# One operator of a fused image network: two sums of a tile by an accumulating DMA, and the convolution's groups shifted to straddle two tiles

## The chip, the cores and the metric

The kernel runs on 8 cores of one Trainium2 chip. Each core works on 2 of the 16 images and exchanges nothing with the others. The metric is the device time of the slowest core in microseconds. Three runs of the kernel before gave 1626.96, 1629.51 and 1633.19 us, median 1629.51.

## The reference

Two layers on x of 16 x 64 x 192 x 192 float32. Each layer is made of one kind of operator, called `ddf` here, three in all per image:

```python
s = conv1x1(x, Ws) + bs               # 9 maps per pixel, normalised over the 9 taps
g = mean of x over the image          # -> two small products -> cf, 9 factors per channel
out = sum over t of patch_t(x) * cf[:, :, t] * s[:, t]      # t: the 9 taps of a 3x3 window

layer 0:  a = leaky(ddf0(x));  y = x + conv3x3(a, Wc) + bc
layer 1:  out = y + ddf2(relu(ddf1(y)))
```

So per image there is ddf0, a dense 3x3 convolution from 64 to 64 channels, ddf1 and ddf2.

## The kernel before, in words

**Tiles.** The 128 partitions hold 64 channels of the upper and of the lower half of the image. A tile is 4 rows of each half, 128 x 768 float32; an operator has 24 tiles (`TILES`). For each tile nine positions are run, one per tap; `step` in each engine's block is one tile.

**One position.** TensorE copies the normalised map of the tap to 64 channels (`spread_filter`, line 1218, into one of two PSUM buffers `spread`). VectorE multiplies patch, factor and map in one instruction (line 1054), and writes the product to a slot of `prod` in SBUF. TensorE may refill a `spread` buffer only when VectorE has read it: the copy of position k waits for the product of position k-2.

**Sums.** The nine products of a tile of ddf0 are added in SBUF. In most tiles VectorE adds two pairs (`gather`, line 949: the product of tap 1 or 3 is left in PSUM and added to that of tap 0 or 2), and GpSimd does the other six sums (line 570), in the order of `ADDS_OWN`; `TOTAL` is the buffer `prod[:, i % 2]`. In every third tile (`LIGHT`: 5, 8, 11, 14, 17, 20) VectorE adds one pair and GpSimd does seven sums (`ADDS_LIGHT`). A slot is written again only when GpSimd has read it (`freed`, the semaphore `sum_step`). A gather occupies its PSUM buffer, so the copy two positions later waits for it too (`pair_ready`).

**After the sums.** ScalarE makes the leaky result of tile i-1 during tile i (`leaky`, line 677). SyncE then sends it with four DMAs (`pair_rows`, line 428) into `img_b` in the layout for the convolution.

**Convolution.** It runs beside the tiles, one group of output rows per tile, in twelve pieces (`convolve`, line 1261): six `ROW_PAIR` pieces of 4 TensorE instructions and six `HALF_ROWS` pieces of 4. `CONV_AT` says at which position of a tile each piece stands; `CONV_AT_SPLIT` does for the first tile of ddf1. Groups run during tiles 3 to 23 of ddf0 and 0 to 2 (`EARLY`) of ddf1. A group's even and odd rows are two PSUM banks of `acc`. VectorE adds each to the image (`conv_store`, line 962): the even one at position 7 of the tile (`EVEN_STORE`), the odd one at position 1 of the next (`ODD_STORE`). A group may start only when the result rows it needs have landed (`paired`) and the bank has been read (`even_stored`, `conv_stored`).

**The normalised maps** of tile i+2 are made during tile i by a chain over three engines: `variance` (TensorE, position 1), four ScalarE instructions, `normalise` (VectorE, line 854, position 3), then three roundings on ScalarE with `take_high` (TensorE, position 5) after the first and `take_middle` (position 7) after the second, a store to HBM and two loads. On ScalarE the leaky result of tile i-1 stands between the first and the second rounding. `filt` for tile i+3 stands at position 6.

**Order.** Every engine's program is written out by hand and runs in order; semaphores join them.

**First tile of ddf1.** Its factors depend on all of ddf0 (`SPLIT_ORDER`): six products are made without the factor and scaled later by ScalarE, and taps 1 and 3 come last, behind the computation of the factors.

## Time and profile before

| | us |
|---|---|
| median of three runs | 1629.51 |
| the profiled execution | 1629.89 |
| its span, first to last instruction, slowest core (core 2) | 1628.0 |
| spans of the eight cores | 1622.2 to 1628.0 |
| mean granted TensorE clock of the cores | 0.970 to 0.975 |

```
PE    busy 1431.9 (88%)
DVE   busy 1494.3 (92%)
POOL  busy 1401.2 (86%)
ACT   busy  599.5 (37%)
```

PE is TensorE, DVE is VectorE, ACT is ScalarE, POOL is GpSimd; SPq is the DMA queue of SyncE. "L570" is line 570 of the kernel. A busy share is an average over the whole span; what sets the length of a stage is read from the order in time of each engine in that stage. A row of a timeline gives the start, the duration, the instruction, how many such stand in a row (x12), and in brackets how long the engine was idle before it and whose result ended that. A duration runs until the result is written; the next instruction may start a little earlier, so the distance from one start to the next (the pitch) is shorter than the duration.

### The profile page before, as it was taken

The numbers are of one execution on the slowest core, as the hardware profiler recorded it, in microseconds if no ns is written. First come the engines' busy times: TensorE is split into PE (matmuls) and PEld (weight loads), VectorE is DVE, ScalarE is ACT, GpSimd is POOL, SyncE is SP. The second block draws the span as 40 slices with busy tenths as digits, with TensorE's granted clock in tenths as the row PEclk, the third lists the DMA queues.
The fourth block names the chain that finished last, engine by engine and source line by source line (L and its number), as shares of the span: only waits on it lengthen the run. The fifth ranks groups of instructions, "written<-read, shape, count | busy, mean of one in ns | idle before, by whom it ended". The sixth has DMA issues, their size and how long they took to land.

```text
span 1628.0 us, 23888 instructions; the slowest of 8 cores (1622.2 to 1628.0 us)
## 1 busy us (share of the span) xinstructions
PE 1431.9 (88%) x8002; PEld 509.1 (31%) x8011; DVE 1494.3 (92%) x1834; ACT 599.5 (37%) x1664; POOL 1401.2 (86%) x790
## 2 busy tenths in 40 slices
PE   2689999988999989989888999998899998998997
PEld 1122222223333333333332222222333333333332
DVE  3599999998999988999999999999999998899996
ACT  3433333343443424444433333333333433333331
POOL 0299999979999967999889999997999996799997
PEclk9899999998999989999999999999899999899999
DMA  9522222221222234656422222222222212233332
GB/s 171 103 60 49 57 52 52 58 54 52 62 78 64 75 84 123 159 152 154 135 72 47 60 49 57 52 50 54 64 63 62 80 63 70 87 101 101 104 101 76
DMA packets 150043, 130.57 MB, mean 80 GB/s; under 512 B 44130, under 2 KB 137442, under 8 KB 149922
## 3 DMA queue, kind: packets, MB, share of 16 engines
q1 hardware_dynamic: 149922, 129.05, 30.7%
q8 instruction: 64, 1.05, 0.3%
q14 instruction: 57, 0.47, 0.1%
HBM read 50.75 MB, written 58.98 MB: 67 GB/s over the span
## 4 chain that ended last, share of the span: by engine, by line
PE 38%; DVE 28%; issue 14%; POOL 14%; DMA 2%; SPq 2%; ACT 1%; POOLq 0%; DVEq 0%; ACTq 0%
PE acc L1186 17%; POOL prod L570 14%; DVE prod L1054 13%; PE spread L1218 10%; PE acc L1261 7%; DVE spread L1054 4%; DVE acc L1054 4%; DVE prod L949 3%; DVE img_a L962 1%; DMA img_a<-in_x 1%; DVE prod L1081 1%; PE p_chain L1146 1%; SPq L384 1%; PE p_chain L1154 1%; PE p_norm L1167 1%
## 5 line engine op out<-in xcount | busy, mean ns | idle before, releaser
L570 POOL TENSOR_TENSOR prod<-prod 128x768 f32<-128x768 f32 x782 | 1400.4, 1818 | 220.1 <-DVE prod L1054 94.1
L1054 DVE SCALAR_TENSOR_TENSOR prod<-img_a,cf,spread 128x768 f32<-128x768 f32 x705 | 691.9, 1011 | 44.9 <-PE spread L1218 33.5
L1218 PE MATMUL spread<-filters,wcopy 54*128 54x384 bf16 x2592 | 444.1, 338 | 134.4 <-DVE prod L1054 53.8
L1186 PE MATMUL acc<-prod,ident 128*128 128x384 f32 x1080 | 505.9, 553 | 5.5 <-DVE acc L1054 4.1
L1261 PE MATMUL acc<-img_b,wconv 128*64 128x384 f32 (+3 forms) x2400 | 367.0, 496 | 2.7 <-DMA img_b<-result 2.5
L1054 DVE SCALAR_TENSOR_TENSOR prod<-img_b,cf,spread 128x768 f32<-128x768 f32 x336 | 327.9, 1011 | 17.0 <-PE spread L1218 10.2
L1218 PEld LDWEIGHTS spread<-filters,wcopy 54*128 54x128 bf16 x2592 | 130.7, 93 | 678.9 <-issue 371.9
L1186 PEld LDWEIGHTS acc<-prod,ident 128*128 128x128 f32 x1080 | 166.4, 193 | 104.3 <-issue 93.4
L617 ACT ACTIVATE parts<-p_norm 128x192 bf16<-128x192 f32 x144 | 47.7, 331 | 284.2 <-PE p_norm L1167 284.2
L597 ACT ACTIVATE rstd<-p_chain,masks 128x192 f32<-128x192 f32 x144 | 60.8, 422 | 244.5 <-PE p_chain L1154 244.5
L1261 PEld LDWEIGHTS acc<-img_b,wconv 128*64 128x64 f32 (+1 forms) x2400 | 98.8, 134 | 88.1 <-issue 85.2
L612 ACT ACTIVATE parts<-p_norm 128x192 bf16<-128x192 f32 x144 | 47.7, 331 | 208.2 <-DVE p_norm L854 202.9
L1054 DVE SCALAR_TENSOR_TENSOR spread<-img_a,cf,spread 128x768 f32<-128x768 f32 x96 | 97.8, 1019 | 2.8 <-PE spread L1218 2.7
L1154 PE MATMUL p_chain<-squares,wvar 128*128 128x192 f32 x288 | 89.0, 392 | 12.5 <-ACT squares L588 12.5
L622 ACT ACTIVATE parts<-p_norm 128x192 bf16<-128x192 f32 x144 | 47.0, 326 | 104.5 <-PE p_norm L1174 104.5
L949 DVE TENSOR_TENSOR prod<-prod,spread 128x768 f32<-128x768 f32 x90 | 85.2, 947 | 0.2
L602 ACT ACTIVATE rstd<-rstd,masks 128x192 f32<-128x192 f32 x144 | 65.7, 456 | 4.7
L1154 PEld LDWEIGHTS p_chain<-squares,wvar 128*128 128x128 f32 x288 | 45.3, 196 | 60.8 <-issue 44.2
L854 DVE SCALAR_TENSOR_TENSOR p_norm<-p_chain,bcol,rstd 128x192 f32<-128x192 f32 x144 | 60.7, 422 | 3.7 <-ACT rstd L604 3.7
L655 ACT ACTIVATE result<-acc 128x768 f32<-128x768 f32 x48 | 39.0, 812 | 66.7 <-PE acc L1186 66.7
L588 ACT ACTIVATE squares<-p_chain,bcol 128x192 f32<-128x192 f32 x144 | 60.6, 421 | 3.6 <-PE p_chain L1146 3.6
L962 DVE SCALAR_TENSOR_TENSOR img_a<-acc,bconv,img_a 128x384 f32<-128x384 f32 (+1 forms) x100 | 59.3, 597 | 0.0
(97 smaller groups left out, 816.7 us busy)
## 6 DMA issues: line engine op xcount, KB each, us to landing
parts_dram<-parts SPq DMA_DIRECT2D x144, 144.0 KB, 1.8
img_b<-result SPq DMA_DIRECT2D x192, 96.0 KB, 2.2
y_dram<-img_a SPq DMA_DIRECT2D x48, 384.0 KB, 2.7
kept<-y_dram SPq DMA_DIRECT2D x48, 384.0 KB, 3.6
result_dram<-result SPq DMA_DIRECT2D x96, 192.0 KB, 3.6
img_a<-in_x SPq DMA_DIRECT2D x44, 384.0 KB, 7.6
filters<-parts_dram SPq DMA_DIRECT2D x288, 40.5 KB
img_a<-in_x SPq DMA_DIRECT2D x4, 432.0 KB, 6.9
```

Source lines behind the costliest of these rows:

```text
L570: nc.gpsimd.tensor_tensor(out=dst, in0=dst, in1=prod[:, slots[tap], :], op=ALU.add).then_inc(sum_step, 1)
L588: nc.scalar.activation(squares[:], p_filt, ACT.Square, bias=bcol[:, ddf:ddf + 1]).then_inc(squares_ready, 1)
L597: nc.scalar.activation(rstd[:], p_var, ACT.Ln, bias=masks[:, 3:4]).then_inc(inv_step, 1)
L602: nc.scalar.activation(rstd[:], rstd[:], ACT.Ln, bias=masks[:, 2:3]).then_inc(inv_step, 1)
L854: nc.vector.scalar_tensor_tensor(out=normed, in0=p_filt, scalar=bcol[:, ddf:ddf + 1], in1=rstd[:], op0=ALU.add, op1=ALU.mult).then_inc(nor ...
L949: nc.vector.tensor_tensor(out=flat(dst), in0=flat(prod[:, slot, :]), in1=psum_rows(spread[buf]), op=ALU.add).then_inc(pair_ready, 1)
L962: op = nc.vector.scalar_tensor_tensor(out=y, in0=part, scalar=bconv[:, 0:1], in1=y, op0=ALU.add, op1=ALU.add)
L1054: nc.vector.scalar_tensor_tensor(out=dst, in0=patch, scalar=cf[:, min(ddf, 1), tap:tap + 1], in1=psum_rows(spread[buf]), op0=ALU.mult, op1 ...
L1154: nc.tensor.matmul(p_var, lhsT=wvar[:], rhs=squares[:], start=True, stop=True).then_inc(var_ready, 1)
L1186: return nc.tensor.matmul(psum_rows(acc, 2 * chunk, 2), lhsT=ident[:], rhs=flat(prod[:, slot, chunk * CHUNK:(chunk + 1) * CHUNK]), start=F ...
L1218: mm = nc.tensor.matmul(psum_rows(spread[(par + pos) % 2], 2 * chunk, 2), lhsT=wcopy[c, tap, :], rhs=flat(filters[c, par, :]), start=True, ...
L1261: mm = nc.tensor.matmul(psum_rows(acc[m], 2 * odd + j, count), lhsT=weights, rhs=rows(img_b[rows_in], at, count, v), start=piece in OPENS ...
```

## The change

In tiles 3 to 22 of ddf0 (`folds`) the products of taps 0 and 1 stay in SBUF, and one DMA issued by GpSimd (`fold`) adds both of them to the products of taps 2 and 3: `prod[:, 4:6] += prod[:, 2:4]`, 128 x 1536 float32. VectorE's only gather of the tile is at tap 5. GpSimd does five sums. The fold of tile i+1 is issued by GpSimd ahead of its last sum of tile i, once the first four products of tile i+1 are there. GpSimd's sum of tap 2 waits for the fold (`folded`), and so does VectorE's first product of the next tile. `prod` has ten slots instead of nine. The distinction of light tiles is gone, and so is the separate table for the first tile of ddf1. The pieces of a group stand at positions 4 to 8 of a tile and 0 to 3 of the next; the even rows are stored at position 2 and the odd rows at position 5 of the next tile. In all other tiles the sums stay as they were.

```diff
--- before.py
+++ after.py
@@ -64,7 +64,6 @@
 PAIRED = (1, 3)
 TOTAL = None
 ADDS_OWN = ((TOTAL, 3), (5, 4), (TOTAL, 6), (5, 7), (TOTAL, 8), (TOTAL, 5))
-ADDS_LIGHT = ((TOTAL, 2), (TOTAL, 3), (5, 4), (TOTAL, 6), (5, 7), (TOTAL, 8), (TOTAL, 5))
 ADDS_SHARED = ((TOTAL, 1), (5, 2), (TOTAL, 3), (5, 4), (TOTAL, 5))
 ADDS_SPLIT = ((8, 4), (TOTAL, 3), (7, 6), (8, 5), (TOTAL, 7), (TOTAL, 8))
 ADDS_LAST = ((TOTAL, 1), (5, 2), (TOTAL, 3))
@@ -72,8 +71,9 @@
 SCALED = (4, 8, 6, 7, 5)
 SLOTS = {1: 2, 2: 3, 3: 4, 4: 5, 5: 6, 6: 7, 7: 8}
 SLOTS_0 = {0: 2, 2: 3, 3: 3, 4: 4, 5: 5, 6: 6, 7: 7, 8: 8}
-SLOTS_LIGHT = {**SLOTS_0, 3: 2}
-LIGHT = tuple(i for i in range(3, TILES - 2) if i % 3 == 2)
+ADDS_FOLD = ((TOTAL, 6), (TOTAL, 2), (TOTAL, 3), (TOTAL, 7), (TOTAL, 8))
+SLOTS_FOLD = {0: 2, 1: 3, 2: 4, 3: 5, 4: 6, 6: 7, 7: 8, 8: 9}
+FOLD_FIRST, FOLD_LAST = 3, TILES - 2
 START = 14
 EARLY = 3
 SPLITS = ((0, 0), (1, 0))
@@ -94,16 +94,12 @@
 OPENS = ((ROW_PAIR, 0, 0), (HALF_ROWS, 0, 1))
 CLOSES = ((HALF_ROWS, 2, 0), (ROW_PAIR, 2, 1))
 
-CONV_AT = {1: ((ROW_PAIR, 0, 0), (ROW_PAIR, 1, 0)), 2: ((ROW_PAIR, 2, 0),),
-           3: ((HALF_ROWS, 0, 0), (HALF_ROWS, 0, 1)), 4: ((HALF_ROWS, 1, 0), (HALF_ROWS, 1, 1)),
-           5: ((HALF_ROWS, 2, 0), (HALF_ROWS, 2, 1)), 6: ((ROW_PAIR, 0, 1),), 7: ((ROW_PAIR, 1, 1),),
-           8: ((ROW_PAIR, 2, 1),)}
-CONV_AT_SPLIT = {1: ((ROW_PAIR, 0, 0),), 2: ((ROW_PAIR, 1, 0), (ROW_PAIR, 2, 0)),
-                 4: ((HALF_ROWS, 0, 0), (HALF_ROWS, 0, 1), (HALF_ROWS, 1, 0), (HALF_ROWS, 1, 1)),
-                 5: ((HALF_ROWS, 2, 0), (HALF_ROWS, 2, 1)), 7: ((ROW_PAIR, 0, 1), (ROW_PAIR, 1, 1)),
-                 8: ((ROW_PAIR, 2, 1),)}
-EVEN_STORE = (0, 7)
-ODD_STORE = (1, 1)
+CONV_AT = {4: ((ROW_PAIR, 0, 0),), 5: ((ROW_PAIR, 1, 0),), 6: ((ROW_PAIR, 2, 0),),
+           7: ((HALF_ROWS, 0, 0), (HALF_ROWS, 0, 1)), 8: ((HALF_ROWS, 1, 0), (HALF_ROWS, 1, 1))}
+CONV_NEXT = {0: ((HALF_ROWS, 2, 0), (HALF_ROWS, 2, 1)), 1: ((ROW_PAIR, 0, 1),), 2: ((ROW_PAIR, 1, 1),),
+             3: ((ROW_PAIR, 2, 1),)}
+EVEN_STORE = (1, 2)
+ODD_STORE = (1, 5)
 
 
 NORMALISE_AT = 3
@@ -135,7 +131,7 @@
         img_b = sb("img_b", [P, IMG])
 
 
-        prod = sb("prod", [P, 9, TILE])
+        prod = sb("prod", [P, 10, TILE])
         wcopy_f32 = prod[:, 0, 0:TAPS * HALVES]
         result = sb("result", [P, 2, TILE])
         wsum = prod[0:C, 2, 0:(TAPS + 1) * C]
@@ -235,6 +231,7 @@
         spread_ready = sem("spread_ready")
         product_ready = sem("product_ready")
         sum_step = sem("sum_step")
+        folded = sem("folded")
         dve_sum_step = sem("dve_sum_step")
         acc_ready = sem("acc_ready")
         residual_joined = sem("residual_joined")
@@ -286,21 +283,25 @@
                 return ADDS_LAST
             if unscaled(im, ddf, i):
                 return ADDS_SPLIT
-            if light(ddf, i):
-                return ADDS_LIGHT
+            if folds(ddf, i):
+                return ADDS_FOLD
             return ADDS_OWN if alone(ddf, i) else ADDS_SHARED
 
-        def light(ddf, i):
-
-            return ddf == 0 and i in LIGHT
+        def folds(ddf, i):
+
+            return ddf == 0 and FOLD_FIRST <= i <= FOLD_LAST
+
+        def folds_done(im, i):
+
+            return (im * (FOLD_LAST - FOLD_FIRST + 1) + i - FOLD_FIRST + 1) * 16
 
         def slots_of(ddf, i):
 
-            return SLOTS_LIGHT if light(ddf, i) else SLOTS_0 if alone(ddf, i) else SLOTS
+            return SLOTS_FOLD if folds(ddf, i) else SLOTS_0 if alone(ddf, i) else SLOTS
 
         def gathered(ddf, i):
 
-            return () if not alone(ddf, i) else PAIRED[:1] if light(ddf, i) else PAIRED
+            return (5,) if folds(ddf, i) else PAIRED if alone(ddf, i) else ()
 
         def added(im, ddf, i=0):
 
@@ -540,6 +541,13 @@
 
             pool.wait_ge(weights_ready, 1)
 
+            def fold(m):
+
+                pool.wait_ge(product_ready, m * TAPS + 4 + PRIMED)
+                nc.gpsimd.dma_start(prod[:, SLOTS_FOLD[2]:SLOTS_FOLD[3] + 1, :],
+                                    prod[:, SLOTS_FOLD[0]:SLOTS_FOLD[1] + 1, :],
+                                    accum_op=ALU.add).then_inc(folded, 16)
+
             def step(im, ddf, i, par):
 
                 own = alone(ddf, i)
@@ -548,6 +556,11 @@
                 positions = list(order(im, ddf, i))
                 last_add = {}
                 for k, (into, tap) in enumerate(adds(im, ddf, i)):
+                    if folds(ddf, i) and folds(ddf, i + 1) and (into, tap) == ADDS_FOLD[-1]:
+                        fold(m + 1)
+                    if folds(ddf, i) and tap == 2:
+
+                        pool.wait_ge(folded, folds_done(im, i))
                     fresh = [t for t in (into, tap) if t is not TOTAL and t not in last_add]
                     if own and into is TOTAL and TOTAL not in last_add:
 
@@ -570,6 +583,8 @@
                     nc.gpsimd.tensor_tensor(out=dst, in0=dst, in1=prod[:, slots[tap], :],
                                             op=ALU.add).then_inc(sum_step, 1)
                     last_add[into] = last_add[tap] = k
+                if not folds(ddf, i) and folds(ddf, i + 1):
+                    fold(m + 1)
 
             for im in range(IMAGES):
                 for ddf in range(DDFS):
@@ -1017,13 +1032,16 @@
                             if (count := freed(im, ddf, i, slot)) is not None:
 
                                 dve.wait_ge(sum_step, count)
+                            if ddf == 0 and folds(ddf, i - 1) and pos == 0:
+
+                                dve.wait_ge(folded, folds_done(im, i - 1))
                             if ddf == 0 and i == 0 and pos == 0 and not split:
 
                                 dve.wait_ge(cf_step, (im * DDFS + 1) * CF_STEPS)
                             if ddf == 0 and i == 0 and tap == 1:
 
                                 dve.wait_ge(tile_done, im * (2 * TILES) + PRIMED - 1)
-                            if own and tap == 1 and (ddf == 0 and i >= 2 or ddf == 1 and i < 2):
+                            if own and tap == (5 if folds(ddf, i) else 1) and (ddf == 0 and i >= 2 or ddf == 1 and i < 2):
 
                                 dve.wait_ge(leaky_done, im * TILES + ddf * TILES + i - 1 + PRIMED)
                             if ddf == 1 and 2 <= i < EARLY + 2 and tap == (1 if own else 0):
@@ -1063,9 +1081,12 @@
                             if tap in gathered(ddf, i):
 
                                 dve.wait_ge(product_ready, n * TAPS + pos + 1 + PRIMED)
-                            if own and tap == 1:
+                            if folds(ddf, i):
+                                if tap == 5:
+                                    gather(ddf, i, tap, SLOTS_FOLD[4], prod[:, par, :], buf)
+                            elif own and tap == 1:
                                 gather(ddf, i, tap, SLOTS_0[0], prod[:, par, :], buf)
-                            if own and tap == 3 and not light(ddf, i):
+                            elif own and tap == 3:
                                 gather(ddf, i, tap, SLOTS_0[2], prod[:, SLOTS_0[3], :], buf)
                             if split and pos == 5:
                                 mean(im, ddf)
@@ -1201,7 +1222,7 @@
                 pe.wait_ge(product_ready, n * TAPS + pos - 1 + PRIMED)
                 if pos >= 2 and (held := order(im, ddf, i)[pos - 2]) in gathered(ddf, i):
 
-                    pe.wait_ge(pair_ready, pairs_summed(im, ddf, i) + PAIRED.index(held) + 1)
+                    pe.wait_ge(pair_ready, pairs_summed(im, ddf, i) + gathered(ddf, i).index(held) + 1)
                 if unscaled(im, ddf, i - 1) and pos < 2:
 
                     pe.wait_ge(pair_ready, pairs_summed(im, ddf, i - 1) + pos + 1)
@@ -1306,9 +1327,10 @@
                                 pe.wait_ge(tile_done, finished(im, 1))
                             warm(WARM)
                         convolving = ddf == 0 and i >= 3 or ddf == 1 and i < EARLY
-                        conv_at = CONV_AT_SPLIT if (ddf, i) in SPLITS else CONV_AT
-                        if pos in conv_at and convolving:
-                            group((ddf * TILES + i - 2) % GROUPS, conv_at[pos])
+                        if pos in CONV_NEXT and (ddf == 0 and i >= 4 or ddf == 1 and i <= EARLY):
+                            group((ddf * TILES + i - 3) % GROUPS, CONV_NEXT[pos])
+                        if pos in CONV_AT and convolving:
+                            group((ddf * TILES + i - 2) % GROUPS, CONV_AT[pos])
                         if pos == (VARIANCE_AT if convolving else 0) and second:
                             variance(n + 2)
                         if last_of is not None:
```

## Rows read from the trace of the kernel before

**Rows 1.** Windows of the trace: tiles 5 to 22 of ddf0, first image; busy us by engine.

```profile
121.55:334.57 213.02, 197.25 (x1402) 62.26 (x1402) 203.42 (x247) 74.72 (x252) 203.47 (x114) 1.00 0.23 53
```

**Rows 2.** Timeline of GpSimd, 60 to 420 us.

```profile
257.99 34.41 POOL L570 TENSOR_TENSOR prod<-prod 128x768 f32<-128x768 f32 x19 [1.10 <-DVE prod L949]
```

**Rows 3.** Timeline of VectorE in ddf0, three tiles, 257 to 296 us.

```profile
261.30 1.01 DVE L1054 SCALAR_TENSOR_TENSOR prod<-img_a,cf,spread 128x768 f32<-128x768 f32 x1 [0.51 <-PE spread L1218]
...
272.54 1.01 DVE L1054 SCALAR_TENSOR_TENSOR prod<-img_a,cf,spread 128x768 f32<-128x768 f32 x1 [0.51 <-PE spread L1218]
...
277.29 0.94 DVE L949 TENSOR_TENSOR prod<-prod,spread 128x768 f32<-128x768 f32 x1
278.15 1.01 DVE L1054 SCALAR_TENSOR_TENSOR prod<-img_a,cf,spread 128x768 f32<-128x768 f32 x1
...
280.00 0.42 DVE L854 SCALAR_TENSOR_TENSOR p_norm<-p_chain,bcol,rstd 128x192 f32<-128x192 f32 x1
280.33 0.95 DVE L949 TENSOR_TENSOR prod<-prod,spread 128x768 f32<-128x768 f32 x1
...
284.67 1.01 DVE L1054 SCALAR_TENSOR_TENSOR prod<-img_a,cf,spread 128x768 f32<-128x768 f32 x1 [0.51 <-PE spread L1218]
285.60 0.61 DVE L962 SCALAR_TENSOR_TENSOR img_a<-acc,bconv,img_a 128x384 f32<-128x384 f32 x1
286.13 1.93 DVE L1054 SCALAR_TENSOR_TENSOR prod<-img_a,cf,spread 128x768 f32<-128x768 f32 x2
```

**Rows 4.** Timeline of TensorE in the same tiles, 258 to 296 us.

```profile
265.52 0.59 PE L1154 MATMUL p_chain<-squares,wvar 128*128 128x192 f32 x2
266.05 0.34 PE L1218 MATMUL spread<-filters,wcopy 54*128 54x384 bf16 x2
...
281.42 0.34 PE L1218 MATMUL spread<-filters,wcopy 54*128 54x384 bf16 x2 [0.82 <-DVE prod L949]
281.69 0.88 PE L1261 MATMUL acc<-img_b,wconv 64*64 64x384 f32 x8
282.50 0.26 PE L1167 MATMUL p_norm<-parts,minus 128*128 128x192 bf16 x1
282.69 0.34 PE L1218 MATMUL spread<-filters,wcopy 54*128 54x384 bf16 x2
282.96 0.87 PE L1261 MATMUL acc<-img_b,wconv 128*64 128x384 f32 x4
283.75 0.53 PE L1146 MATMUL p_chain<-img_a,wfilt 128*32 128x192 f32 x8
284.22 0.34 PE L1218 MATMUL spread<-filters,wcopy 54*128 54x384 bf16 x2
```

**Rows 5.** DMA issues of the page: KB of each, us from issue to landing.

```profile
img_b<-result SPq DMA_DIRECT2D x192, 96.0 KB, 2.2
img_a<-in_x SPq DMA_DIRECT2D x44, 384.0 KB, 7.6
```

**Rows 6.** DMA queues, 820 to 825 us: busy share and GB/s in 40 slices.

```profile
DMA  0000005316699864428679999999998673100000
GB/s 0 0 0 0 6 12 55 49 37 169 172 255 301 98 74 98 98 98 246 221 295 393 369 418 418 393 369 393 393 393 344 246 295 123 74 25 25 0 0 0
```

**Rows 7.** Timeline of ScalarE in the same tiles, 257 to 296 us.

```profile
281.64 0.84 ACT L677 ACTIVATE result<-prod 128x768 f32<-128x768 f32 x1 [0.85 <-POOL prod L570]
...
282.79 0.33 ACT L617 ACTIVATE parts<-p_norm 128x192 bf16<-128x192 f32 x1 [0.21 <-PE p_norm L1167]
```

**Rows 8.** Timeline of SyncE's DMA queue in ddf0, 250 to 300 us.

```profile
258.27 2.85 SPq L428 DMA_DIRECT2D img_b<-result  x4
```

**Rows 9.** Timeline of TensorE, second tile of ddf1, first image.

```profile
363.86 2.83 PE L1261 MATMUL acc<-img_b,wconv 128*64 128x384 f32 x8
```

**Rows 10.** Timeline of VectorE, second tile of ddf1, first image.

```profile
368.14 1.01 DVE L1054 SCALAR_TENSOR_TENSOR prod<-img_a,cf,spread 128x768 f32<-128x768 f32 x1 [1.63 <-PE spread L1218]
```

## The prediction, on record before the changed kernel ran

> **What bounds the kernel now.** First the busy shares of the page: VectorE 92%, TensorE 88%, GpSimd 86%, so three engines near their ends and no single one. The change touches mainly tiles 3 to 22 of ddf0, so I read that stage by itself. In its window [rows 1] 18 tiles take 213.02 us, 11.83 each; VectorE is busy 203.42 of them, GpSimd 203.47, TensorE 197.25 (10.96 a tile). The timeline of GpSimd shows 19 sums in 34.41 us, 1.81 each, and 1.10 us of waiting in three tiles [rows 2]: GpSimd is full, but what ends its wait is VectorE's gather. The timeline of VectorE shows where its own time goes [rows 3]: one idle stretch of 0.51 us in each tile, at position 7, ended by TensorE's copy. From one such product to the next it is 11.24 us in a light tile (261.30 to 272.54) and 12.13 in another (272.54 to 284.67). Over the twenty tiles that change, 14 of them not light, the mean is 11.86.
>
> Why TensorE is late at position 7 stands in its timeline [rows 4]: the copy of position 5 needs the buffer that the gather of position 3 reads, so it starts at 281.42, 0.14 after that gather ends (280.33 + 0.95), and from there TensorE works without a gap up to the copy of position 7 at 284.22; VectorE's product starts 0.45 later. So a tile is bound by a loop of two legs: TensorE from the end of a gather, then VectorE until its next gather.
>
> **Pitches** (start to start). VectorE [rows 3]: product 0.92 (1.93 for two less the last one's 1.01), store of the convolution 0.53 (285.60 to 286.13), `normalise` 0.33 (280.00 to 280.33), gather 0.86 (277.29 to 278.15), 0.95 until its result is there. TensorE [rows 4]: copy 0.27, two half-row pieces 0.81, one row pair 0.79 (282.96 to 283.75), `take_high` or `take_middle` 0.19, `variance` 0.53 (265.52 to 266.05).
>
> **The changed tile, if the fold is never late.** There is one gather, at position 5. Behind it TensorE does the copy of position 7 (0.14 after the gather), and then without a gap: position 7 0.27 + 0.81 + 0.19 = 1.27; position 8 1.08; position 0 1.08 (now with two half-row pieces); position 1 0.27 + 0.79 + 0.53 = 1.59; then 0.45 to VectorE's product 2. Together 5.61. VectorE goes on without a gap: product 2 and the even store 1.45, product 3 and `normalise` 1.25, product 4 0.92, product 5 and the odd store 1.45, the gather's 0.95. Together 6.02. The loop is 11.63 us. VectorE has 0.86 less work than in a tile that was not light, but both stores now stand in its own leg, and it gets back only 0.23 of the mean 11.86. Over 20 tiles in each of 2 images: 9.2 us.
>
> **What hides the rest in that tile.** GpSimd: five sums, 9.1 us of 11.63, so some 2.5 us are free for issuing the DMA. Counted from the tile's product 0, products 1, 2 and 3 start at 1.07, 2.67 and 4.1 and product 3 is there at 5.1; product 6 starts at 8.6 and is there at 9.6. GpSimd does tap 6 to 11.5, tap 2 to 13.3, tap 3 to 15.1, tap 7 to 16.95, which is 5.3 of the next tile. The new product 3 overwrites tap 3's slot at 11.63 + 4.1 = 15.7: 0.6 us of margin.
>
> **The moved convolution.** TensorE's work is the same (10.96 a tile), one piece or a pair of half rows at each position instead of none at position 0 and two at position 1. The four DMAs into `img_b` take 2.85 us of SyncE's queue [rows 8] and the last lands some 2.2 later [rows 5]. With the new order GpSimd's last sum of tile i-1 ends about 8 us after tile i's start and the leaky result about 9.2, so the rows are there at about 14.4. A group that opens at position 4 of the next tile needs them at 16.3; one that opened at position 1, as now, would need them at 12.5 and would wait. So I cost the move at nothing, with 1.9 us of cover; without the cover TensorE would pay the difference in every tile.
>
> **The edges.** In the second tile of ddf1 TensorE comes out of the wait for the factors at the lower of its two clock levels: two row pairs at position 1 take 2.83 us [rows 9], against 0.79 each above, and VectorE idles 1.63 us there [rows 10]. One piece now stands there instead of two: about 1.4 us less. In the tile before it, the even store of 0.53 stood at position 7, right behind the factors, where nothing covers it; it goes to position 2, where VectorE waits anyway. Together 1.9 us an image, 3.8 in all. Costed at nothing: tile 3 has no stores and its first four positions no pieces (about 2.1 us less than 11.63), while the fourth tile of ddf1 gets four pieces and the even store (some 1.6 more) and three tiles that still gather twice cost about 0.1 more each; bounds for all these together, 2 us less and 4 more.
>
> **The fold's own time** is the one cost that no row shows. Call L the time from GpSimd reaching it to its landing. Two things wait for it. VectorE's product 0 of the next tile: the loop fold, product 0 to product 3, fold. And GpSimd's tap 2: fold, 0.14, three sums of 1.81, next fold, so a tile cannot be shorter than L + 5.57, which is the tighter of the two. It shows from L = 6.06 on. Bounds of L: a DMA from SBUF to SBUF of 96 KB lands in 2.2 us [rows 5]; the engines moved 393 to 418 GB/s where they were full [rows 6], so its bytes are 0.25 of that and 1.95 is fixed. The fold's 768 KB (786,432 B) at 400 GB/s are 1.97: L = 3.9 if each byte passes once, 5.9 if both summands must be read. The far end is the load of 384 KB beside other loads, 7.6 [rows 5]: 1.95 + 2 x 5.65 = 13.2, a tile of 18.8 us and some 270 us more in all. I take 5.9, since its row is the only one from SBUF to SBUF.
>
> The Trainium skill, Collectives: The Full Stack, section The bandwidth ceiling, says that a transfer which adds runs at half a copy's rate, not because of the sum but because it reads two sources on one ring. No row here has an adding DMA to test it; by it the sum is the one with 5.9, without it that with 3.9, and both give 11.63.
>
> **Sum.** 1629.9 (the profiled execution) - 9.2 - 3.8 = 1616.9. The median of the three runs is 0.4 lower than that execution: **1616.5 us**.
>
> **Rivals.**
> (a) *The fold lands just late, 6.2 to 6.6 us.* For it: its descriptors must be made by GpSimd, which issues no DMA in the trace before, and its last part runs beside the DMAs into `img_b`. Against: these are issued at about 9.2, when a fold begun at 5.3 is nearly through. At 6.4, the middle, a tile takes 11.97, which eats up the edges too: 1630. On this the Trainium skill, DMA: Bandwidth & Descriptors, section Specifications, gives about 1 us to the first byte for a DMA issued by GpSimd against about 0.6 by SyncE; no run shown here has the first kind. By that rule alone 5.9 would become 6.3 and the kernel 1626, which is this case.
> (b) *Slower: the fold becomes the bound.* Place: GpSimd's sum of tap 2 waits in each of the 40 tiles, with VectorE's product 0 just behind. Price: 40 x (L + 5.57 - 11.86) - 3.8; it decides from L = 6.4 and costs over 8 us from 6.6. At 7.1 a tile takes 12.67 and the kernel 1658. For it: only 0.16 us lie between my 5.9 and the point where it shows, and 1 us of making descriptors or of sharing the queues is little. Against: nothing but the estimate.
> (c) *The issue holds GpSimd.* Behind it stand the last sum of tile i-1, its leaky result, and then on ScalarE the second rounding, 1.15 us after leaky starts [rows 7], which `take_middle` at position 7 needs. Up to about 1.3 us of issue is free; 2 us would make a tile 12.2 to 12.3, and the kernel about 1640.
>
> **Chances.** Forecast 0.48; (a) 0.20; (b) 0.25; (c) 0.07. What differs by under 0.5% (8.1 us) can't be told from no change. For faster by more, a tile must be at most 11.75 us, so L at most 6.18: most of the forecast and a little of (a), 0.45. Within: the rest of the forecast, most of (a), a little of (c), 0.22. Slower: (b), most of (c), the upper end of (a), 0.33. The forecast's own range is 1609 to 1623; to hold 8 in 10 the range goes up to 1660 (L about 7.1) and leaves the longer folds out.
>
> **What would show it.** In ddf0 of the changed kernel, VectorE's tiles 11.6 us apart, with idle time at positions 0 to 2 ended by TensorE and none at product 0 ended by the fold; GpSimd with five sums and about 1 to 2 us idle ended by VectorE; TensorE's copy of position 7 waiting for the gather. In the second tile of ddf1 VectorE's wait near 0.3 instead of 1.63. Wrong would be: GpSimd idle ahead of the sum of tap 2 until a DMA lands, and tiles as long as that landing plus 5.57; landings above 6.1; a rounding that ends after TensorE reaches `take_middle`; or TensorE waiting for `img_b` at position 4.

## The result: 1636.36 us, some 0.3% slower than before

The changed kernel takes 1636.36 us (median of 16 runs), the kernel before, run beside it on the same chips, 1630.22 us. The ratio is 1.0031, with a 95% interval of 1.0018 to 1.0045: about 5 us slower, where 13 us faster was forecast. (All ratios here leave out executions in which one die ran at a lower clock; some medians still hold them, so where the two differ the ratio is to be read.) That is within the 0.5% called no change, and inside the stated range, but on the other side of the forecast.

The page of the changed kernel, its slowest core, shows the totals:

```profile
span 1630.2 us, 23871 instructions; the slowest of 8 cores (1623.2 to 1630.2 us)
...
PE 1444.3 (89%) x8011; PEld 503.9 (31%) x8011; DVE 1476.5 (91%) x1806; ACT 597.0 (37%) x1664; POOL 1346.9 (83%) x778
...
q0 software_dynamic: 5760, 31.46, 9.9%
...
PE 38%; DVE 27%; DMA 15%; POOL 10%; issue 8%; SPq 1%; ACT 1%; DVEq 0%; POOLq 0%; ACTq 0%
...
prod<-prod POOLq DMA_DIRECT2D x40, 768.0 KB, 5.9
...
img_b<-result SPq DMA_DIRECT2D x192, 96.0 KB, 2.4
```

VectorE lost 18 us of work (1494.3 before) and GpSimd 54 (1401.2), as intended, and the span is no shorter. TensorE has the same work but is busy 12 us longer (1431.9 before); the convolution's matmuls alone went from 367.0 to 383.0. The fold lands 5.9 us after its issue, the value that was taken. The leaky rows for `img_b` land in 2.4 instead of 2.2 [rows 5]. The chain that ended last now holds 15% DMA, nearly all of it folds.

**Where the time went.** For each kernel I worked out the tile lengths from VectorE's first product of each tile, as means over the 8 cores in its profiled execution, for image 1 / image 2:

| | before | changed | changed less before |
|---|---|---|---|
| tile 3 of ddf0 | 12.80 / 12.17 | 15.09 / 14.13 | +2.3 / +2.0 |
| tiles 4 to 22, mean | 11.86 / 11.88 | 11.77 / 11.81 | -1.7 / -1.3 for all 19 |
| tile 23 | 12.13 | 12.22 | +0.1 |
| ddf1, first tile | 15.95 | 16.48 | +0.5 |
| second | 14.12 / 13.96 | 13.07 / 13.20 | -1.1 / -0.8 |
| third | 12.29 | 12.47 | +0.2 |
| fourth | 10.16 / 10.14 | 10.85 / 10.89 | +0.7 |
| fifth | 11.91 | 12.88 / 12.19 | +1.0 / +0.3 |

Together +3.8 us for both images; the rest of the 5 lies within what the measurement can tell. The forecast for the same stretch was -13.0. Of the 16.8 us between them, 5.7 are missing in tiles 4 to 22 (38 of them at 0.23 would be 8.7, and 3.0 came), 4.7 in tile 3, and the other 6.4 in ddf1 and tile 23. So the miss has three parts, and two thirds of it lie outside the ordinary fold tiles.

**The ordinary fold tile.** The waits of the changed kernel from 121 to 335 us, with the total, the number of times and the longest:

```profile
POOL prod L583 <- DVE prod L1072: 19.7, 18, 1.6
PE spread L1239 <- DVE prod L964: 12.0, 19, 0.8
POOL prod L583 <- DMA prod<-prod: 8.7, 17, 1.2
DVE prod L1072 <- DMA prod<-prod: 7.5, 17, 1.1
```

The first two were predicted: GpSimd waits about 1.1 us a tile for VectorE, and TensorE once for the gather, 0.6 on the mean and at most 0.8. The last two were named as what would show the forecast wrong. Nearly every fold is waited for, by GpSimd and by VectorE. GpSimd's timeline shows the loop:

```profile
177.21 0.87 POOL L547 DMA_DIRECT2D prod<-prod  x1
177.82 2.11 POOL L583 TENSOR_TENSOR prod<-prod 128x768 f32<-128x768 f32 x1
180.99 1.82 POOL L583 TENSOR_TENSOR prod<-prod 128x768 f32<-128x768 f32 x1 [1.06 <-DVE prod L1072]
183.22 5.74 POOL L583 TENSOR_TENSOR prod<-prod 128x768 f32<-128x768 f32 x3 [0.41 <-DMA prod<-prod]
188.90 0.88 POOL L547 DMA_DIRECT2D prod<-prod  x1
189.50 2.12 POOL L583 TENSOR_TENSOR prod<-prod 128x768 f32<-128x768 f32 x1
192.67 1.82 POOL L583 TENSOR_TENSOR prod<-prod 128x768 f32<-128x768 f32 x1 [1.05 <-DVE prod L1072]
195.67 5.73 POOL L583 TENSOR_TENSOR prod<-prod 128x768 f32<-128x768 f32 x3 [1.18 <-DMA prod<-prod]
```

From the issue (177.21) to the sum of tap 2 (183.22) are 6.01 us, and from there to the next issue (188.90) 5.68: 11.69. Three sums take 5.74, not 3 x 1.81 = 5.43. The 1.81 of before [rows 2] is a mean over two kinds of sums. Most followed a sum into another accumulator (the buffer that a sum adds into) and started 1.77 to 1.78 us after it; tap 5 behind tap 8 started 1.90 after, and tap 3 behind tap 2 in a light tile 1.97 (medians over the 8 cores, tiles 4 to 22 of the first image). Here all five sums go into one accumulator and start 1.96 apart. A sum itself takes 1.82: in one accumulator it starts only when the one before it is written, else a little sooner. The same loop stands in VectorE's timeline (266.23 us is product 0 and 268.60 product 2):

```profile
262.04 0.94 DVE L964 TENSOR_TENSOR prod<-prod,spread 128x768 f32<-128x768 f32 x1
...
266.23 1.94 DVE L1072 SCALAR_TENSOR_TENSOR prod<-img_a,cf,spread 128x768 f32<-128x768 f32 x2 [0.35 <-DMA prod<-prod]
268.60 1.01 DVE L1072 SCALAR_TENSOR_TENSOR prod<-img_a,cf,spread 128x768 f32<-128x768 f32 x1 [0.43 <-PE spread L1239]
```

VectorE waits for the fold and again for TensorE. TensorE's copy of position 7 starts at 263.13, 0.15 after the gather ends (262.04 + 0.94), and VectorE's product 2 at 268.60: 5.62, against 5.61 predicted.

**Late folds.** 188.90 above is one: its tap 2 starts 6.77 us later, and that tile is longer by the difference. Of 320 folds (8 cores, 40 each) there are 50 whose last packet ends more than 0.3 us later after the issue than in the median one. The DMA view of that fold (queue: packets, MB, share; then issues with KB and us to landing):

```profile
q0 software_dynamic: 144, 0.79, 57.7%
q1 hardware_dynamic: 409, 0.28, 17.9%
q8 instruction: 1, 0.02, 0.8%
...
prod<-prod POOLq DMA_DIRECT2D x1, 768.0 KB, 6.7
img_b<-result SPq DMA_DIRECT2D x4, 96.0 KB, 2.9
```

and of the one before it:

```profile
q0 software_dynamic: 144, 0.79, 65.7%
q1 hardware_dynamic: 223, 0.16, 11.5%
...
prod<-prod POOLq DMA_DIRECT2D x1, 768.0 KB, 5.9
```

The late one shared the engines with an instruction fetch (q8; in others q14). Over all folds, with one window of 6.5 us from the issue: 46 of the 176 with such a packet in it are late, and 4 of the 144 without. In the example the fetch's packet starts only 5.86 us after the issue, when nearly all of the fold's own packets are through, and lasts 0.92; so it may have held up the landing more than the data.

### The profile page after: what moved, and what is told of

Its sections match the earlier page's. It is cut to its first block, busy times and chain, and to the rows that moved or that the text cites. A ratio compares the mean times of both kernels' runs of the same rounds, so it can differ in the third digit from the quotient of the medians.

```text
span 1630.2 us, 23871 instructions; the slowest of 8 cores (1623.2 to 1630.2 us)
## 1 busy us (share of the span) xinstructions
PE 1444.3 (89%) x8011; PEld 503.9 (31%) x8011; DVE 1476.5 (91%) x1806; ACT 597.0 (37%) x1664; POOL 1346.9 (83%) x778
## 4 chain that ended last, share of the span: by engine, by line
PE 38%; DVE 27%; DMA 15%; POOL 10%; issue 8%; SPq 1%; ACT 1%; DVEq 0%; POOLq 0%; ACTq 0%
PE acc L1207 22%; DVE prod L1072 15%; DMA prod<-prod 13%; PE spread L1239 10%; POOL prod L583 10%; DVE acc L1072 4%; DVE prod L1102 3%; PE acc L1282 2%; DVE spread L1072 2%; DMA img_a<-in_x 1%; PE acc L1180 1%; SPq L385 1%; PE p_chain L1175 1%; DVE prod L964 1%; DVE p_norm L869 1%
## 5 line engine op out<-in xcount | busy, mean ns | idle before, releaser
L583 POOL TENSOR_TENSOR prod<-prod 128x768 f32<-128x768 f32 x730 | 1323.2, 1831 | 271.5 <-DVE prod L1072 140.8
L1072 DVE SCALAR_TENSOR_TENSOR prod<-img_a,cf,spread 128x768 f32<-128x768 f32 x733 | 721.7, 1010 | 69.3 <-PE spread L1239 32.9
L1207 PE MATMUL acc<-prod,ident 128*128 128x384 f32 x1080 | 503.8, 551 | 4.1 <-DVE acc L1072 4.1
L1282 PE MATMUL acc<-img_b,wconv 128*64 128x384 f32 (+3 forms) x2400 | 383.0, 503 | 0.0
L632 ACT ACTIVATE parts<-p_norm 128x192 bf16<-128x192 f32 x144 | 46.8, 325 | 256.0 <-PE p_norm L1188 256.0
L627 ACT ACTIVATE parts<-p_norm 128x192 bf16<-128x192 f32 x144 | 47.7, 331 | 230.3 <-DVE p_norm L869 223.7
L1282 PEld LDWEIGHTS acc<-img_b,wconv 128*64 128x64 f32 (+1 forms) x2400 | 94.0, 134 | 77.1 <-issue 76.9
L692 ACT ACTIVATE result<-prod 128x768 f32<-128x768 f32 x48 | 40.5, 843 | 116.4 <-POOL prod L583 116.4
L1072 DVE SCALAR_TENSOR_TENSOR spread<-img_a,cf,spread 128x768 f32<-128x768 f32 x68 | 69.1, 1017 | 3.4 <-PE spread L1239 3.1
L964 DVE TENSOR_TENSOR prod<-prod,spread 128x768 f32<-128x768 f32 x62 | 58.6, 946 | 0.4
```

Source lines behind the costliest of these rows:

```text
L583: nc.gpsimd.tensor_tensor(out=dst, in0=dst, in1=prod[:, slots[tap], :], op=ALU.add).then_inc(sum_step, 1)
L964: nc.vector.tensor_tensor(out=flat(dst), in0=flat(prod[:, slot, :]), in1=psum_rows(spread[buf]), op=ALU.add).then_inc(pair_ready, 1)
L1072: nc.vector.scalar_tensor_tensor(out=dst, in0=patch, scalar=cf[:, min(ddf, 1), tap:tap + 1], in1=psum_rows(spread[buf]), op0=ALU.mult, op1 ...
L1207: return nc.tensor.matmul(psum_rows(acc, 2 * chunk, 2), lhsT=ident[:], rhs=flat(prod[:, slot, chunk * CHUNK:(chunk + 1) * CHUNK]), start=F ...
L1282: mm = nc.tensor.matmul(psum_rows(acc[m], 2 * odd + j, count), lhsT=weights, rhs=rows(img_b[rows_in], at, count, v), start=piece in OPENS ...
```

## The experiments

Nine kernels in all; each ratio is to the kernel before. The first five take the change apart.

**e1: the convolution's move alone.** Sums, slots and gathers as before; pieces and stores as in the changed kernel.

```diff
-FOLD_FIRST, FOLD_LAST = 3, TILES - 2
+LIGHT = tuple(i for i in range(3, TILES - 2) if i % 3 == 2)
-            if folds(ddf, i):
-                return ADDS_FOLD
+            if light(ddf, i):
+                return ADDS_LIGHT
```

> The kernel before with only the convolution's pieces and stores moved (positions 4 to 8 and 0 to 3 of the next, stores at 2 and 5); sums as before, no fold. Theory 1 (the loop of two legs sets a tile): with two gathers a tile becomes 12.23 instead of 12.13, a light one about 11.0 instead of 11.24, mean 11.8 to 11.9 against 11.86; the edges behind ddf0 cost what they cost in the changed kernel (first tile of ddf1 +0.5, second -0.9, third to fifth +1.8 us), tile 3 costs nothing extra. In all -1 to +3 us. Theory 2 (the move itself is what costs the changed kernel its time): +4 us or more, and tile 3 at 15 us here too.

Measured: 1636.47 us, ratio 1.0037 (1.0022 to 1.0052). The move costs 6 us by itself, so neither theory held as it stood: the total is that of theory 2, but tile 3 is 13.93 / 13.60 (+1.1 / +1.4) and not 15. The fourth tile of ddf1 is +0.6 / +0.7, the fifth +1.0 / +1.4, while the second gains 0.8 / 1.0. Of the tiles between, those with two gathers are 12.30 to 12.37 instead of 12.13, the light ones 11.15 instead of 11.24. By the tile lengths of its profiled execution (8.6 us longer than before, more than the ratio says) 3.4 us of the cost lie in tiles 4 to 22, where this kernel still gathers twice in most tiles, and 5.2 at the edges. So the step that costed the move at nothing was wrong here. The 3.4 can't be carried over to the changed kernel, which gathers once there.

**e2: the fold alone,** with the pieces and stores of before.

```diff
-EVEN_STORE = (1, 2)
-ODD_STORE = (1, 5)
+EVEN_STORE = (0, 7)
+ODD_STORE = (1, 1)
```

(and the table of pieces of before, one tile at positions 1 to 8.)

> The changed kernel with the convolution and its stores where they were before. If the move of the convolution is needed, because the result rows of tile i-1 reach img_b only some 2.8 us after the next tile starts, TensorE waits for img_b at position 1 in each of the 20 tiles, about 2 us: tiles of 13 to 13.7, +45 to +75 us in all. If the move is not needed, the tiles stay at 11.7 and the time near the changed kernel's.

Measured: 1721.15 us, ratio 1.0568 (1.0523 to 1.0613): +92 us, more than expected. Its waits name the cause:

```profile
PE acc L1286 <- DMA img_b<-result: 62.0, 41, 2.7
```

There are 41 waits of 1.5 us, about one for each of the 40 fold tiles, and the mean granted clock is 0.92 to 0.95 on its cores against 0.97 in the changed kernel, so TensorE's own work grew too (busy 521.3 us at the accumulating matmuls, 503.8 in the changed kernel). Most tiles run 13 to 16 us. The move is needed with the fold, as predicted ("one that opened at position 1 would wait").

**e3: the slot of tap 5 in tiles that don't fold.** In the changed kernel tile 3 shows three things. VectorE waits 2.86 us, for GpSimd:

```profile
103.81 1.01 DVE L1072 SCALAR_TENSOR_TENSOR prod<-img_a,cf,spread 128x768 f32<-128x768 f32 x1 [2.86 <-POOL prod L583]
...
110.39 1.01 DVE L1072 SCALAR_TENSOR_TENSOR prod<-img_a,cf,spread 128x768 f32<-128x768 f32 x1 [1.47 <-PE spread L1239]
```

GpSimd ends tile 2's sums at 103.78 (89.17 + 14.61), the last of them tap 5 out of slot 5, which `SLOTS_FOLD` gives to the new tap 3:

```profile
89.17 14.61 POOL L583 TENSOR_TENSOR prod<-prod 128x768 f32<-128x768 f32 x8
105.14 1.01 POOL L547 DMA_DIRECT2D prod<-prod  x1 [1.36 <-DVE prod L1072]
```

and TensorE, without pieces at positions 0 to 3, idles and falls to the lower of its two clock levels (1.2 instead of 2.4 GHz; the granted clock from 101 to 105 us is 0.50), so that a row pair takes 1.55 instead of 0.87:

```profile
101.01 0.50 PE L1239 MATMUL spread<-filters,wcopy 54*128 54x384 bf16 x2 [0.59 <-DVE prod L1072]
101.44 1.55 PE L1282 MATMUL acc<-img_b,wconv 128*64 128x384 f32 x4
104.89 0.50 PE L1239 MATMUL spread<-filters,wcopy 54*128 54x384 bf16 x2 [1.90 <-DVE prod L1072]
```

The edit takes the slot away from the conflict:

```diff
-SLOTS_0 = {0: 2, 2: 3, 3: 3, 4: 4, 5: 5, 6: 6, 7: 7, 8: 8}
+SLOTS_0 = {0: 2, 2: 3, 3: 3, 4: 4, 5: 9, 6: 6, 7: 7, 8: 8}
```

> The changed kernel with one number changed: tap 5 of the tiles that don't fold lies in slot 9 instead of slot 5. Theory 1 (tile 3's product 3 waits for GpSimd's last sum of tile 2, because both use slot 5; TensorE idles and its clock falls): the wait of 2.86 us at position 3 of tile 3 goes, tile 3 falls from 15.1 and 13.9 us to 9.5 to 11, the whole by 6 to 10 us against the changed kernel, so 2 to 6 us below the kernel before. Rival (the wait is replaced by one for the fold): tile 3 or 4 stays as long, within 2 us of the changed kernel.

Measured: 1632.11 us, ratio 0.9998 (0.9982 to 1.0015), and tile 3 at 12.27 / 11.73, 2.8 / 2.4 shorter. That is some 5 us off the changed kernel, a little under the 6 to 10 expected, since tile 3 did not fall to 9.5 to 11: the rival's wait for the fold took the place of a part of the wait that went. Its VectorE runs five products through without the wait; what is late next stands at 110.44, product 0 of tile 4:

```profile
97.58 4.74 DVE L1072 SCALAR_TENSOR_TENSOR prod<-img_a,cf,spread 128x768 f32<-128x768 f32 x5 [0.56 <-PE spread L1239]
...
110.44 2.91 DVE L1072 SCALAR_TENSOR_TENSOR prod<-img_a,cf,spread 128x768 f32<-128x768 f32 x3 [0.95 <-DMA prod<-prod]
```

The first fold is issued at 104.17, behind all of GpSimd's sums, and product 0 starts 6.27 us later, as it lands.

**e4: the fold as a plain copy.** Same bytes written, no adding; the sums of taps 0 and 1 are left out.

```diff
-                                    prod[:, SLOTS_FOLD[0]:SLOTS_FOLD[1] + 1, :],
-                                    accum_op=ALU.add).then_inc(folded, 16)
+                                    prod[:, SLOTS_FOLD[0]:SLOTS_FOLD[1] + 1, :]).then_inc(folded, 16)
```

> The changed kernel with the fold as a plain copy of the same two slots (the sums of taps 0 and 1 are lost); everything else stays. Theory 1 (an adding DMA reads two sources and takes twice the time in the engines): landing 3.9 to 4.3 us instead of 5.9, no wait for it anywhere, tiles 11.6 us and none above 11.8: 4 to 7 us less than the changed kernel. Rival (the adding costs nothing, the fixed part is long): landing stays at 5.5 or more and the time too.

Measured: 1633.12 us, ratio 1.0000 (0.9979 to 1.0022), with each fold tile at 11.62 or 11.63. From its page and its GpSimd timeline:

```profile
prod<-prod POOLq DMA_DIRECT2D x40, 768.0 KB, 3.6
```

```profile
257.57 0.57 POOL L547 DMA_DIRECT2D prod<-prod  x1
258.16 1.83 POOL L582 TENSOR_TENSOR prod<-prod 128x768 f32<-128x768 f32 x1
```

The copy lands after 3.6 us, so even a late one is hidden. (Expected were 3.9 to 4.3.) This is the loop of TensorE and VectorE by itself, 11.62 us against 11.63 predicted, the best-confirmed number of the prediction. It also bounds what a faster fold can bring to tiles 4 to 22: (11.79 - 11.63) x 38 = 6 us, which with the slow edges left still gives no gain over before. The issue on GpSimd is 0.57 for the copy, 0.87 for the adding one.

The adding fold takes 2.4 us more than the copy (5.93 and 3.55, medians of 320); both of its summands read, at 400 GB/s [rows 6], had been estimated at 1.97 more. Its first packet starts 0.3 us later, 1.42 instead of 1.12 after the issue, and from there to the end of its last packet are 4.15 us instead of 2.15: 2.0 more, as estimated. That it reads two sources isn't seen in the trace; the size of the difference fits it. The Trainium skill, Collectives: The Full Stack, section The bandwidth ceiling, gives two source reads as the reason why ReduceScatter runs at half of AllGather's rate. Here, in one transfer within a core and no ring, the adding fold's packets take 1.93 times as long as the copy's, which agrees.

**e5: GpSimd's sums in two chains.**

```diff
-ADDS_FOLD = ((TOTAL, 6), (TOTAL, 2), (TOTAL, 3), (TOTAL, 7), (TOTAL, 8))
+ADDS_FOLD = ((TOTAL, 6), (TOTAL, 2), (7, 3), (TOTAL, 8), (TOTAL, 7))
```

> The changed kernel with GpSimd's five sums in another shape: total+6, total+2, 7+3, total+8, total+7, so that the two sums behind total+2 don't each wait for the one just before. Theory 1 (three sums in one chain start 1.96 us apart instead of 1.81, and with the fold's 5.9 us they set the tile at 11.67): GpSimd's three sums from the landing to the next fold take 5.4 instead of 5.7, an ordinary tile falls to 11.63 (VectorE's and TensorE's loop), one with a late fold by 0.3: 3 us less in all. Rival (the landing alone sets the tile, through VectorE's product 0): no difference, within 1 us.

Measured: 1625.51 us, ratio 0.9975 (0.9962 to 0.9988). Its GpSimd does three sums in 5.38 us:

```profile
266.19 5.38 POOL L583 TENSOR_TENSOR prod<-prod 128x768 f32<-128x768 f32 x3 [0.17 <-DMA prod<-prod]
```

Two sums of the changed order (row of e8, which has it too) stand against two in one chain (row of e4):

```profile
271.85 3.59 POOL L583 TENSOR_TENSOR prod<-prod 128x768 f32<-128x768 f32 x2 [0.19 <-DMA prod<-prod]
```

```profile
263.51 3.78 POOL L582 TENSOR_TENSOR prod<-prod 128x768 f32<-128x768 f32 x2 [0.17 <-POOL prod L582]
```

Less the 1.82 of the second, they start 1.77 and 1.96 apart. The median fold tile is 11.62, and the mean 11.66 instead of 11.79, for late folds are mostly caught up. So the single chain was what put GpSimd's loop above TensorE's and VectorE's. The gain on the changed kernel was expected to be 3 us and is 9 by the ratios, 5.7 by the tile lengths of the profiled executions (5.3 of them in tiles 4 to 22); the rest of the 9 was not traced. This one line turns the change from slower into faster than before, by 4 us. It also takes 0.5 off the first tile of ddf1: there VectorE's `edges` waits for ScalarE's last mean, which follows GpSimd's last sum, 0.81 us in the changed kernel and 0.30 here (0.58 before).

**e6: the copying fold with the even store one position earlier.** With the fold hidden, what binds is the two legs; a store moved from position 2 to 1 leaves VectorE's leg for its idle time. (Sums of taps 0 and 1 left out, as in e4.)

```diff
-EVEN_STORE = (1, 2)
+EVEN_STORE = (1, 1)
```

> The run with the fold as a plain copy (the sums of taps 0 and 1 are lost), and the even rows stored at position 1 instead of 2. Theory 1 (TensorE's leg from the gather to product 2, VectorE's from there): the store leaves VectorE's leg and lies in its wait before product 2, so the tile falls from 11.63 to 11.1 to 11.25, 15 us less in all than with the store at 2. Rival (TensorE's own work of 10.96 or a wait at another place is the limit): 11.5 or more.

Measured: 1624.75 us, ratio 0.9963 (0.995 to 0.9977); tiles of 11.45. They fell by 0.18, not by 0.4 to 0.5. A wait of VectorE that the forecast did not have now stands in nearly every tile, and has about the size of what is missing:

```profile
254.04 1.01 DVE L1071 SCALAR_TENSOR_TENSOR prod<-img_a,cf,spread 128x768 f32<-128x768 f32 x1 [0.26 <-POOL prod L582]
```

This is product 3 waiting for its slot, the place for which the prediction had counted 0.6 us of margin. The wait was read and not taken away by itself.

**e7: the slot and a busy TensorE.** e3 with filler matmuls at positions 0 to 3 of tile 3, to tell the clock from the late first fold.

```diff
-                        if ddf == 0 and i < WARM_STEPS and last_of is None:
+                        if ddf == 0 and (i < WARM_STEPS or i == 3 and pos < 4) and last_of is None:
```

> The run with tap 5 in slot 9, and three dummy matmuls (as tiles 0 to 2 have them) at each of positions 0 to 3 of tile 3, where the moved convolution leaves TensorE idle. Theory 1 (its clock falls in that gap, and the pieces at positions 4 and 5 run at the lower level): the pieces take 0.87 us instead of 1.3 to 1.55, tile 3 falls by 0.5 to 1.5 us an image, 1 to 3 us in all. Rival (the fold's landing sets tile 4's first product anyway, 0.95 us of wait stands there): less than 0.5 us.

Measured: 1632.11 us, ratio 1.0014 (0.9994 to 1.0034); tile 3 12.21 / 11.74, as in e3. TensorE stayed at its upper level (its first piece there takes 0.87):

```profile
102.31 0.87 PE L1282 MATMUL acc<-img_b,wconv 128*64 128x384 f32 x4
```

but VectorE gives the time back at the fold:

```profile
109.83 2.91 DVE L1072 SCALAR_TENSOR_TENSOR prod<-img_a,cf,spread 128x768 f32<-128x768 f32 x3 [1.22 <-DMA prod<-prod]
```

The rival held: with the slot free, tile 3 ends when its late fold lands, whatever the clock.

**e8: the repairs together:** e3's slot, e5's sums, e6's store (with the adding fold) and e7's filler.

> Everything together that should help: tap 5 in slot 9, the mixed sums, the even store at position 1, the dummy matmuls in tile 3. Theory 1: VectorE's and TensorE's loop falls to about 11.25, GpSimd's with the fold (5.9 + 5.45 + 0.1) is the bound: tiles of 11.45, 40 x 0.4 = 16 us below the kernel before, the edges give and take 2: 1612 to 1619 us, ratio 0.990 to 0.993. Rival (late folds and the edges eat it): ratio 0.996 or more.

Measured: ratio 0.9896 (0.9882 to 0.9911), 17 us faster than before. Fold tiles have a median of 11.3, less than with the copy and one chain (11.45): both the store's place and the two chains count. It is also less than the 11.45 expected here, because three sums were priced at 5.45 for GpSimd's loop: in its timeline 5.98 us pass from the issue of a fold to the sum of tap 2 and only 5.32 from there to the next issue, 11.30 together. The mean of the tiles is 11.43, since a shorter tile leaves less to hide a late fold in.

**e9: the first fold of an image earlier,** ahead of GpSimd's last sum of tile 2, and no filler; the other repairs of e8 stay. (The issue behind all of tile 2's sums is taken out with it.)

```diff
-                    if folds(ddf, i) and folds(ddf, i + 1) and (into, tap) == ADDS_FOLD[-1]:
+                    if folds(ddf, i + 1) and (into, tap) == adds(im, ddf, i)[-1]:
                         fold(m + 1)
```

> The kernel with slot 9, mixed sums and the even store at position 1, without the dummy matmuls of tile 3, and the first fold of an image issued ahead of GpSimd's last sum of tile 2 instead of behind it. Theory 1 (tile 3 ends with a wait for a fold that was issued 1.3 to 1.9 us after product 3 was there, behind that sum): tile 3 falls from 12.3 and 11.7 us to 10 to 11, by 1.2 to 2 us an image, 2 to 4 us in all below the run with everything together. Rival (without the dummy matmuls the low clock brings the time back): within 1 us of that run.

Measured: 1612.04 us, ratio 0.9884 (0.9864 to 0.9904). The first fold is issued at 101.25 instead of 104.17 in e3:

```profile
101.25 1.01 POOL L547 DMA_DIRECT2D prod<-prod  x1 [0.26 <-DVE prod L1070]
101.99 2.12 POOL L583 TENSOR_TENSOR prod<-prod 128x768 f32<-128x768 f32 x1
```

and tile 3 takes 10.73 / 10.54, 1.6 / 1.2 less than in e8, as expected. The 2 to 4 us expected of the total did not show; it can't be told from e8's: in image 1 the second and fifth tiles of ddf1 were 1.1 and 1.8 longer in its profiled execution (13.59 and 13.96). It has the lowest ratio found, 1.2% below the kernel before.

**Where the low clock falls in ddf1.** No experiment took this wait by itself, but the timelines show what e1's and the changed kernel's fifth tile have in common. With the last pieces done by position 3 of the fourth tile, TensorE then has only copies to do, idles between them, and falls to its lower level (the granted clock from 405 to 410 us is 0.50, and 0.96 before). In the changed kernel it comes back only after the fourth pair of accumulating matmuls:

```profile
403.43 1.65 PE L1207 MATMUL acc<-prod,ident 128*128 128x384 f32 x2
...
409.47 1.65 PE L1207 MATMUL acc<-prod,ident 128*128 128x384 f32 x2
...
411.44 0.91 PE L1207 MATMUL acc<-prod,ident 128*128 128x384 f32 x2
```

and before in the third:

```profile
404.23 1.48 PE L1186 MATMUL acc<-prod,ident 128*128 128x384 f32 x2
...
405.91 0.91 PE L1186 MATMUL acc<-prod,ident 128*128 128x384 f32 x2
```

A pair more at 1.65 instead of 0.91, and the copies beside it at 0.50 instead of 0.34, is about 1 us, which is what the tile lost in image 1. That this is the cause is argued and not shown. The tile also varies: in e3 and e7, whose code is the same from tile 4 on, it takes 13.33 / 13.02 and 11.85 / 13.14.

## Why the prediction was wrong, step by step

The change was forecast to gain 13 us and lost 5. Three terms failed: GpSimd's loop with the fold (5.7 us in tiles 4 to 22), tile 3 (4.7), and tile 23 with ddf1 (6.4; e5 takes back 1.0 of it in the first tile, and the rest goes with the moved convolution, which costs the same tiles much the same in e1). No one of them accounts for the whole: with the first repaired (e5) the kernel gains 4 us, with most of the second (e3) it equals the kernel before.

- **The loop of the two legs** held: 5.62 for TensorE's leg, and 11.62 for the tile wherever the fold is hidden (e4, e5).
- **The fold's time** held in its total, partly by luck: 5.9 by the profile, with about 6.0 from the issue to the sum that waits. The estimate was a copy of 3.9 and 1.97 for the second summand; the copy takes 3.55 and the adding 2.38 more, so the two errors of 0.4 cancel. And the reason given for 5.9 rather than 3.9 (its row is the only one from SBUF to SBUF) bears on the fixed part alone and does not choose between them.
- **GpSimd's loop was mis-sized; this is the step that failed in ddf0.** It was put at L + 0.14 + 3 x 1.81 = L + 5.57, "shows from L = 6.06". The 1.81 is a mean in which most sums change the accumulator (1.77 to 1.78) and few don't (1.90 to 1.97), and the new list has one accumulator throughout. The three take 5.68 to 5.74, the loop is L + 5.8, and it shows from about L = 5.85, below the 5.9 that was taken. An ordinary tile becomes 11.68 instead of 11.63; above all there was no slack left for the late folds, which make the mean 11.79. e5 changes only this, and its tiles 4 to 22 gain 5.3 of the 5.7 us that were missing there.
- **A spread of L was left out.** The forecast used one value. One fold in six lands 0.3 us or more late, most of them with an instruction fetch beside. Rival (a), a fold just late at 6.2 to 6.6, was right for most of these (some land later, up to 7.4) and wrong as a general value. The figure of about 1 us to the first byte, which the prediction took from the Trainium skill, DMA: Bandwidth & Descriptors, section Specifications, would by its reckoning have given 6.3 for all. The first packet of a copy starts 1.12 us after its issue does, near that figure, and that of an adding fold 1.42 (medians of 320), yet the landing was 5.9. Rival (b) is what happened in small: GpSimd's sum of tap 2 waits in nearly each tile with product 0 behind it, without making a tile longer than before on the mean. Rival (c) didn't happen: the issue shows 0.87 us and the sum behind it 2.11 instead of 1.81, inside the 1.3 that was free.
- **Tile 3 was costed at nothing, and cost 2.3 / 2.0 us.** The prediction counted what pieces and stores it lacks, not which slot each product overwrites: product 3 goes into slot 5, which tile 2's last sum still reads. The same search for the margin of tap 3's slot was made for the ordinary tile and not for the first one. It also took 11.86 for a tile that was 12.80 / 12.17 before. The wait of 2.86 us for the slot is the step that failed here. e3 shows the slot's part, e7 and e9 what comes after it.
- **The moved convolution was costed at nothing.** True for `img_b`: TensorE didn't wait for it (no such wait in the changed kernel's stretch), and e2 shows that it would have. But e1 shows 6 us for the move alone. The pieces are also what keeps TensorE's clock up: tile 3, where four positions have none, shows the fall (and e7 that it is gone with filler there, though the tile gets no shorter), and in ddf1 the low stretch now falls on the heavier matmuls. The bound of +4 us for all edges together was too small for e1's: tile 3 and the fourth and fifth tiles of ddf1 together are +6.3 there, for both images. How much of that is the clock stays open, since no run keeps it up in ddf1.
- **The second tile of ddf1** went the right way, -1.1 / -0.8 instead of -1.4. VectorE's wait is 0.77 us, not near 0.3, against 1.63 before [rows 10]: there is one piece less at position 1, but the half rows now at position 0 also run at the lower level, in 1.56 instead of 0.88.
- **The first tile of ddf1** was to gain 0.5 by the store that left it, and lost 0.5. The store did go, but GpSimd's last sums of tile 23 end later against VectorE's products, and the factors wait for the mean that follows them; e5 gives the time back.

## What to carry to other kernels

Before a chain of sums is priced, look at whether the row that gives its pace alternates between accumulators: one list with one target ran 0.15 us a sum slower here than the mean that it was priced by, and mending that one line turned slower into faster. When a transfer is put between two stages with under 0.2 us of slack, price its spread and not its median, and make the slack first (two chains, a store off the leg). And check the first and the last instance of a changed pattern by themselves: which slot each product overwrites, and what work keeps TensorE busy, were both different there, and these edges cost more than the middle gained.

## What the hardware showed that was not expected

- Sums on GpSimd of 128x768 f32 into the accumulator just written start 1.96 us apart, those into another one 1.77 to 1.78 (three in 5.74 against 5.38), though the profile gives a duration of about 1.82 for each.
- An adding DMA from SBUF to SBUF of 768 KB lands in 5.9 us, the same as a copy in 3.6 (packets over 4.15 and 2.15 us). Issued by GpSimd it holds that queue for 0.87 us (the copy 0.57), and the next sum shows 2.11 instead of 1.82 (behind the copy 1.83).
- Instruction fetches (q8, q14) stand beside 46 of the 50 late folds, though one is only some 0.02 MB and 0.8% of the engines' time in that window. In e4 they stand beside 55 of the 59 late copies. That they are the cause was not tested: no kernel here removes them.
